# Receptances and half of the keys by F32R pieces in the time mixing, and VectorE steps moved at two stage ends

### Which function is being tuned?

```python
x = x + L0_xattn(layernorm(x), ctx, ctx, mask, ...)       # first attention
x = x + L0_attn(layernorm(x), ...)                        # time mixing, below
x = x + L0_ffn(layernorm(x), ...)                         # fp4 layer
x = x + L1_xattn(layernorm(x), ctx, ctx)                  # cross attention
x = x + L1_attn(layernorm(x), ...)                        # sparse attention
x = x + L1_ffn(layernorm(x), ...)                         # ternary layer

def _tmix_forward(x, ...):
    xx = shift(x) - x                                     # the token before, less this one
    xxx = x + xx * time_maa_x
    m = tanh(xxx @ time_maa_w1).reshape(b, t, 4, LORA_MIX)
    mw, mk, mv, mr = einsum('btfl,flc->fbtc', m, time_maa_w2)
    xw, xk, xv, xr = (x + xx * (maa + mf) for each of w, k, v, r)
    r, k, v = xr @ W_r, xk @ W_k, xv @ W_v                # 1024x512 @ 512x512 each
    w = exp(-exp(time_decay + tanh(xw @ time_decay_w1) @ time_decay_w2))
    y = _wkv6(r, k, v, w, time_faaaa)                     # scan over 64 tokens, heads of 64
    return (layernorm of y by heads * ln_w + ln_b) @ W_o
```

### Which lines change?

The receptances and the second half of the keys are computed from upper and lower pieces in F32R, twelve matmuls a product in place of four. ScalarE makes the upper pieces of `W_r`, `W_k` and the two mixes, VectorE the lower ones; the lower pieces lie over the fp32 originals, the upper ones over buffers that are free at that time, that of `W_r` over `W_o`, which is therefore loaded only after `r7`. `W_r` is loaded before `W_v`. At the end of the first attention three of the last five quantiser steps stand before the last heads; in the sparse stage the maxima of two tiles stand at step 19 in place of 21, and their rounding at 21 in place of behind the loop.

```diff
 # first attention, VectorE; quantising(b, s, lo, hi) does steps lo to hi of a slot
             magnitudes(LAST, 1)
+            quantising(LAST, 2, 0, 3)
             finish_heads(LAST)
-            quantising(LAST, 2)
+            quantising(LAST, 2, 3)
...
 # time mixing, DMA queue
         @block.sync
         def _(sp):
             loads(sp)
+            sp.wait_ge(proj_full, USE["r7"] + 1)
+            late_load(sp)                                  # W_o
...
 # time mixing, VectorE
+            def rest_of_weight():
+                dve.wait_ge(weight_upper, 1)
+                nc.vector.tensor_tensor(w.W_r_lower[:, :, :], w.W_r[:, :, :], w.W_r_upper[:, :, :].bitcast(F32),
+                                        ALU.subtract).then_inc(weight_lower, 1)
+            def rest_of_key_weight():                       # the same with W_k
+            def rest_of_key_mix(c):                         # the same with mixed[1][:, c, HALF:TOK]
+            def rest_of_mix(j):                             # the same with mixed[3], chunk and half of j
...
                 add_x(0, j)
                 shift(4 + j)
+            rest_of_weight()
+            for j in range(4):
+                rest_of_mix(j)
+            rest_of_key_weight()
             dve.wait_ge(lora_full, 2)
             for j in range(4, 8):
                 ...
                 value(j - 4)
+            for j in range(CH):
+                rest_of_key_mix(j)
+            for j in range(4, 8):
+                rest_of_mix(j)
...
 # time mixing, TensorE
+            def receptance(j):
+                c, tok = place(j)
+                cols = slice(c * P, (c + 1) * P)
+                pe.wait_ge(weight_lower, 1)
+                pe.wait_ge(r_lower, 4 * (j // CH) + 4)
+                pairs = []
+                for kc in range(CH):
+                    upper = upper_piece(j // CH * CH + kc)
+                    pairs += [(w.W_r_upper[:, kc, cols], upper), (w.W_r_lower[:, kc, cols], upper),
+                              (w.W_r_upper[:, kc, cols], w.r_lower[:, kc, tok])]
+                product(f"r{j}", pairs)
+            def late_key(j):                                # the same with W_k and k_upper, k_lower
...
-                turned_out("r", 3, w.W_r, j)                # r0 to r7
+                receptance(j)
-            turned_out("k", 1, w.W_k, 4)                    # k4 to k7
+            late_key(4)
...
 # time mixing, ScalarE
             for j in range(4):
                 key(j)
+                if j == 0:
+                    upper_weight()                          # copy of W_r, 128x2048
+            upper_mix(0)                                    # four copies, 128x512
             low_decay(0)
             lora_tanh(1)
+            upper_key_weight()                              # copy of W_k, 128x2048
             decay(0)
             for f in range(4):
                 act.wait_ge(mix_scaled[f], 4)
+            upper_key_mix()                                 # waits for all mixes, four copies
             for j in range(4):
                 receptance(j)
+            upper_mix(1)                                    # waits for r3, four copies
             low_decay(1)
...
 # the output products, TensorE: the wait for W_o
-            pe.wait_ge(w.product_loaded["o"], 16)
             products_of(2)
             products_of(3)
             turn(0)
             turn(1)
+            pe.wait_ge(w.product_loaded["o"], 16)
             out_product(0)
...
 # sparse stage, VectorE
                 if v == 19:
                     early_normalise()
+                    early_maxima()
                 if v == 21:
-                    early_maxima()
-            early_round()
+                    early_round()
```

More of the change, by code:

```diff
@@ L871, in add_out, with quantising @@
                 nc.vector.tensor_tensor(g.X[:, t, cols], g.X[:, t, cols], bank[:, 0:256], ALU.add).then_inc(x_done, 1)
-            def quantising(b, s):
+            def quantising(b, s, lo=0, hi=STEPS_A_SLOT):
                 it, k0 = b // 2, (b % 2 * 3 + s) * STEPS_A_SLOT
-                for k in range(k0, k0 + STEPS_A_SLOT):
+                for k in range(k0 + lo, k0 + hi):
                     i = k // Q_STEPS
@@ L1327, in loads @@
             sp.dma_start(w.decay_w2[part, :], d.ins['L0_attn_time_decay_w2']).then_inc(w.decay_loaded, 16)
-        for n, to in (("v", w.W_v), ("r", w.W_r), ("o", w.W_o)):
+        for n, to in (("r", w.W_r), ("v", w.W_v)):
             sp.dma_start(to[:, :, :], chunked(d.ins[f'L0_attn_W_{n}'])).then_inc(w.product_loaded[n], 16)
@@ L1331, in loads, with late_load @@
         sp.dma_start(w.diagonal[:, :], d.diagonal).then_inc(w.masks_loaded, 16)
-    return loads
+    def late_load(sp):
+        sp.dma_start(w.W_o[:, :, :], chunked(d.ins['L0_attn_W_o'])).then_inc(w.product_loaded["o"], 16)
+    return loads, late_load
 LEVELS = 7
@@ L1406, with time_mix @@
 USE = {name: n for n, name in enumerate(ORDER)}
-def time_mix(nc, g, w, loads):
+def time_mix(nc, g, w, loads, late_load):
     s = lambda n: g.sems.take(f"tmix_{n}")
@@ L1421, in time_mix @@
     heads = lambda ap: ap.rearrange("p (h n) -> p h n", n=WHD)
+    weight_upper, weight_lower, r_upper, r_lower = s("weight_upper"), s("weight_lower"), s("r_upper"), s("r_lower")
+    key_weight_upper, key_weight_lower, k_upper, k_lower = (s("key_weight_upper"), s("key_weight_lower"), s("k_upper"), s("k_lower"))
+    upper_piece = lambda j: w.r_upper[0][:, j, 0:512] if j < CH else w.r_upper[1][:, j - CH, :]
     mix_bank, bank_of = g.bank[0:4], lambda name: g.bank[4 + USE[name] % 4]
@@ L1503, in add_x @@
                                         ALU.add).then_inc(mix_done[f], 1)
+            def rest_of_weight():
[3 more added lines that the diff above has]
+            def rest_of_key_weight():
+                dve.wait_ge(key_weight_upper, 1)
+                nc.vector.tensor_tensor(w.W_k_lower[:, :, :], w.W_k[:, :, :], w.W_k_upper[:, :, :].bitcast(F32),
+                                        ALU.subtract).then_inc(key_weight_lower, 1)
+            def rest_of_key_mix(c):
+                dve.wait_ge(k_upper, c + 1)
+                nc.vector.tensor_tensor(w.k_lower[:, c, HALF:TOK], w.mixed[1][:, c, HALF:TOK], w.k_upper[c].bitcast(F32),
+                                        ALU.subtract).then_inc(k_lower, 1)
+            def rest_of_mix(j):
+                c, tok = place(j)
+                dve.wait_ge(r_upper, j + 1)
+                nc.vector.tensor_tensor(w.r_lower[:, c, tok], w.mixed[3][:, c, tok], upper_piece(j).bitcast(F32),
+                                        ALU.subtract).then_inc(r_lower, 1)
             def value(t):
@@ L1622, in turned_out @@
                 product(f"{name}{j}", [(weight[:, kc, c * P:(c + 1) * P], w.mixed[f][:, kc, tok]) for kc in range(CH)])
+            def late_key(j):
+                c, tok = place(j)
+                cols = slice(c * P, (c + 1) * P)
+                pe.wait_ge(key_weight_lower, 1)
+                pe.wait_ge(k_lower, CH)
+                pairs = []
+                for kc in range(CH):
+                    pairs += [(w.W_k_upper[:, kc, cols], w.k_upper[kc]), (w.W_k_lower[:, kc, cols], w.k_upper[kc]),
+                              (w.W_k_upper[:, kc, cols], w.k_lower[:, kc, tok])]
+                product(f"k{j}", pairs)
+            def receptance(j):
+                c, tok = place(j)
+                cols = slice(c * P, (c + 1) * P)
+                pe.wait_ge(weight_lower, 1)
+                pe.wait_ge(r_lower, 4 * (j // CH) + 4)
+                pairs = []
+                for kc in range(CH):
+                    upper = upper_piece(j // CH * CH + kc)
+                    pairs += [(w.W_r_upper[:, kc, cols], upper), (w.W_r_lower[:, kc, cols], upper),
+                              (w.W_r_upper[:, kc, cols], w.r_lower[:, kc, tok])]
+                product(f"r{j}", pairs)
             def value(t):
@@ L1706, in _ @@
                 value(j - 4)
-            pe.wait_ge(w.product_loaded["r"], 16)
             for j in range(4):
-                turned_out("r", 3, w.W_r, j)
+                receptance(j)
             low_decay(1)
-            turned_out("k", 1, w.W_k, 4)
+            late_key(4)
             products_of(0)
-            turned_out("k", 1, w.W_k, 5)
+            late_key(5)
             products_of(1)
-            turned_out("k", 1, w.W_k, 6)
-            turned_out("k", 1, w.W_k, 7)
+            late_key(6)
+            late_key(7)
             products_of(2)
             decay(1)
-            turned_out("r", 3, w.W_r, 4)
+            receptance(4)
             products_of(3)
-            turned_out("r", 3, w.W_r, 5)
-            turned_out("r", 3, w.W_r, 6)
+            receptance(5)
+            receptance(6)
             products_of(4)
-            turned_out("r", 3, w.W_r, 7)
+            receptance(7)
             products_of(5)
@@ L1763, in receptance, with upper_weight, upper_key_weight, upper_key_mix @@
```

(29 more changed lines are left out.)

### What does the profiler show before the change?

One profiled execution on the slowest core, in us unless ns is written; L12 is line 12 of the kernel. 1 busy time (PEld: TensorE's weight loads), 2 busy tenths in 40 slices (PEclk: granted clock), 3 DMA queues, 4 the chain that ended last, 5 costly groups with the idle time before them and its releaser, 6 DMA issues. The chain is left out here.

```text
span 1430.3 us, 31765 instructions
## 1 busy us (share of the span) xinstructions
PE 1326.4 (93%) x13487; PEld 929.5 (65%) x13498; DVE 1049.9 (73%) x2068; ACT 592.6 (41%) x1257; POOL 149.2 (10%) x106
## 2 busy tenths in 40 slices
PE   9999999999999999799989889999889898976898
PEld 5677777777777777434556668888756555565343
DVE  5477787777787888775677777867677787477787
ACT  2354444444444444221213432222378887244343
POOL 3200000000000000032000001010010000354620
PEclk9999999999999999899999999999999999978999
DMA  7243333434434433600003300000255562300000
GB/s 269 87 156 107 122 103 124 126 126 144 145 125 144 136 114 99 194 1 0 2 3 106 140 1 1 0 1 1 118 205 211 193 231 74 147 2 2 8 23 30
DMA packets 45961, 136.58 MB, mean 95 GB/s; under 512 B 10959, under 2 KB 11727, under 8 KB 39293
## 3 DMA queue, kind: packets, MB, share of 16 engines
q1 hardware_dynamic: 45820, 134.56, 27.3%
HBM read 117.47 MB, written 17.07 MB: 94 GB/s over the span
## 5 line engine op out<-in xcount | busy, mean ns | idle before, releaser
L777 ACT ACTIVATE l0x_prob<-l0x_prob,l0x_negmax 128x512 f32<-128x512 f32 x128 | 90.9, 712 | 175.5 <-DVE l0x_negmax L844 175.5
L635 PE MATMUL bank<-l0x_ctxT,l0x_upper_k 128*128 128x512 f32 x256 | 106.7, 417 | 1.3 <-PEq L311 1.3
L648 PE MATMUL bank<-l0x_upper_v,l0x_ctxT 128*128 128x512 f32 x256 | 104.7, 409 | 0.0
L650 PE MATMUL bank<-l0x_upper_v,l0x_ctxT_lower 128*128 128x512 f32 x256 | 100.8, 394 | 0.0
L637 PE MATMUL bank<-l0x_ctxT,l0x_lower_k 128*128 128x512 f32 x256 | 100.8, 394 | 0.0
L649 PE MATMUL bank<-l0x_lower_v,l0x_ctxT 128*128 128x512 f32 x256 | 100.6, 393 | 0.0
L636 PE MATMUL bank<-l0x_ctxT_lower,l0x_upper_k 128*128 128x512 f32 x256 | 100.4, 392 | 0.0
L1224 DVE CUSTOM_DVE_ANT_0 l1x_prob<-bank,l1x_zeros 128x512 f32<-128x512 f32 x128 | 80.8, 687 | 16.3 <-PE bank L1090 16.3
L1105 PE MATMUL bank<-ident,l1x_prob 128*128 128x128 f32 x512 | 79.7, 290 | 12.2 <-ACT l1x_prob L1175 9.3
L1175 ACT ACTIVATE l1x_prob<-l1x_prob,l1x_negmax 128x512 f32<-128x512 f32 x128 | 91.0, 714 | 0.0
L1105 PEld LDWEIGHTS bank<-ident,l1x_prob 128*128 128x128 f32 x512 | 56.2, 144 | 50.3 <-ACT l1x_prob L1175 41.4
(11 more groups left out here) (363 smaller groups left out, 3059.8 us busy)
## 6 DMA issues: line engine op xcount, KB each, us to landing
l0x_whole<-in_turned_context SPq DMA_DIRECT2D x16, 1024.0 KB, 5.4
l1x_KT<-in_turned_context SPq DMA_DIRECT2D x16, 1024.0 KB, 7.3
l1x_ctx<-in_ctx SPq DMA_DIRECT2D x16, 1024.0 KB, 4.9
fp_weight<-l0x_weight_piece SPq DMA_DIRECT2D x24, 352.0 KB, 4.7
f_raw<-fp_weight SPq DMA_DIRECT2D x3, 2816.0 KB, 18.5
l0x_abs_piece<-in_L_ffn_w_gate SPq DMA_DIRECT2D x16, 512.0 KB, 4.5
l0x_abs_piece<-in_L_ffn_w_up SPq DMA_DIRECT2D x16, 512.0 KB, 5.5
l0x_abs_piece<-in_L_ffn_w_down SPq DMA_DIRECT2D x16, 512.0 KB, 4.3
```

Source lines behind the costliest of these rows:

```text
L635: nc.tensor.matmul(bank[:, :], w.upper_k[:, kc, cols], c, start=kc == 0, stop=False)
L648: nc.tensor.matmul(bank[:, :], c, w.upper_v[:, kc, :], start=kc == 0, stop=False)
L650: last = nc.tensor.matmul(bank[:, :], c_lower, w.upper_v[:, kc, :], start=False, stop=kc == CH - 1)
L777: nc.scalar.activation(w.prob[r][:, :], w.prob[r][:, :], ACT.Exp, scale=-1.0, bias=w.negmax[:, p:p + 1], accum_out=w.rowsum[:, b % 2, p:p ...
```

### How long did it take before?

| what | before |
|---|---|
| median of three runs | 1424.08 us |
| the profiled execution, its own time | 1432.07 us |
| its span | 1430.3 us |
| mean granted TensorE clock | 0.974 |
| busy: TensorE matmul, VectorE, ScalarE, GpSimd | 93%, 73%, 41%, 10% |
| 657.6 to 697.0 us (first receptances to second keys): TensorE, VectorE, ScalarE busy | 39.40, 15.47, 8.49 of 39.40 us |

### What did the forecast say?

The prediction took TensorE to be what the others wait for in the time mixing. It summed 6.7 + 2.0 + 1.5 = 10.2 us, from 1424.1 to 1413.9 us, and predicted 1414 us, between 1408 and 1421.

### Faster or slower?

Change in run time: -0.79%.

Ten runs of the changed kernel had a median of 1418.1 us (1409.1 to 1420.92), ten of the kernel before 1424.35 us. Runs of one kernel lie up to 12 us apart, so the comparison goes by the ratio on record: 0.9921 (95% interval 0.9900 to 0.9941), which of 1424.35 us is 11.3 us less (8.4 to 14.2). The two medians alone lie 6.3 us apart, which is less than that interval allows, so the size of the gain is known only roughly. The forecast was 10.2 us less, at 1413.9 us.

The account below looks back on a forecast made before the run.

Parts of the forecast that it names:

- twelve products would gain 0.7 us each, 8.4 us: Time mixing: eight receptances and four keys, each twelve F32R matmuls at 0.23 us (2.76 us) instead of 3.47 us.
- the preparation would mostly fall into VectorE's holes: Time mixing: most piece-making fits VectorE's idle time, one hole 7.75 us; the key weight's pass waits for ScalarE's copy.
- the mixes would start 2 us late: Time mixing, second half: mixes start some 2 us late; TensorE has slack and loses about 1.2 us.
- VectorE's chain from level to level would eat 0.5 us: Later in the time mixing: VectorE's chain between levels costs perhaps another 0.5 us of the gain.
- the time mixing would gain 6.7 us in all: Time mixing in total: 8.4 us gained less 1.7 us lost, 6.7 us.
- three quantiser steps moved into a hole of VectorE would bring 2.0 us: End of the first attention: three steps move into the 2.03 us hole ahead of the last heads, saving 2.0 us.
- the rounding in the sparse stage would bring 1.5 us: End of the sparse stage: rounding of two tiles, about twice 0.76 us, moves to an earlier hole, saving 1.5 us.
- The way to the other side: Time mixing: TensorE waits for pieces, roughly 13 us each on VectorE and ScalarE; near 1438 us; slower by over 1%: 0.05.

Follow-up runs that it names:

- the time mixing's part alone: The changed kernel with both moves at the stage ends undone, F32R pieces kept; ratio 0.9952 (0.9935 to 0.9968) to the kernel before, 6.9 us less.
- the moves alone: The kernel before with only the quantiser steps and the sparse stage's maxima and rounding moved earlier; ratio 0.9966 (0.9945 to 0.9986), 4.9 us less.
- all six traces: One trace each: kernel before, changed kernel, changed without moves, before with only moves, changed with late keys fp32 (1426.69 us), changed without third piece product (1411.0 us).

### Why was the prediction right?

The main cause of the gain is TensorE's own time in the time mixing. A receptance or late key cost four fp32 matmuls of about 0.86 us (3.43 us a product, from the start of four of them to what followed) and costs twelve F32R matmuls of 0.235 us now (2.82 us). Where these products stand TensorE's own time is what counts, at full granted clock: with the third of the three piece products left out, the first four receptances got shorter by 0.237 us for each matmul gone. So the difference reaches the time: from the second half's first mixes to level 5 of the scan it took 84.92 us before and 79.05 us after, 5.87 us less. With the time mixing's part alone the whole kernel ran at 0.9952 of the time before (0.9935 to 0.9968). The Trainium skill, in FP8 and Floating Point Precision, section TensorE Precision Notes, says that true fp32 takes four passes through the array; this case agrees, with a ratio of 0.86 to 0.235, or 3.7.

- That twelve products would gain 0.7 us each, 8.4 us: the mechanism was right and the size a little high. Twelve products gained 2.48 + 4.97 = 7.45 us, 0.62 each, since twelve matmuls take 2.82 us and not 2.76, and the four fp32 matmuls took 3.43 and not 3.47 (the forecast divided a row's length, 13.90 us; from start to start it is 13.73).
- That the preparation would mostly fall into VectorE's holes, and that only the pass over the key weight, waiting for ScalarE's copy, would make the mixes late: right. With the keys' pieces taken out again the stretch went back from 23.93 to 22.36 us (22.35 before the change), and VectorE waited for TensorE there.
- That the mixes would start 2 us late and that TensorE, having slack there, would lose 1.2 us of it: the slack wasn't there. VectorE's mixes started 1.59 us later behind `lora(1)`, the product that opens the second half's mixes (8.27 instead of 6.68 us), and TensorE's next product behind them came 1.58 us later. The loss came out near the forecast because two errors went opposite ways: the delay was smaller than forecast, and all of it was lost.
- Of the four late keys that means 2.64 us gained in their products and 1.58 us lost in getting their weight ready, in these stretches.
- That VectorE's chain from level to level would eat 0.5 us: it took 0.16 us. It is close, though: with eight matmuls a product instead of twelve TensorE waited 1.08 us for it.
- That the time mixing would gain 6.7 us in all: 5.87 us.
- That three quantiser steps moved into a hole of VectorE would bring 2.0 us at the end of the first attention, VectorE being last there: 2.04 us with the moves alone. What comes last is the store of the weights that VectorE rounds behind the quantiser: the time mixing starts 3.38 us after that store is issued (at 580.92 us) in the kernel before and 3.39 us after it (at 578.78 us) in the changed one, and 3.38 or 3.39 us in all six traces, so an earlier end of the rounding is what counts. In the profiled execution of the changed kernel the gain was 1.82 us, since the rounding started 0.16 us later behind the quantiser, when the load of its piece had landed, and its first pass took 0.05 us longer. The output product of the last tokens ran at a low granted clock in that execution (0.68, 5.38 us instead of 3.69) and VectorE's last addition waited 1.06 us for it, but the store had been issued by then, and the wait cost nothing.
- That the rounding in the sparse stage would bring 1.5 us, "twice 0.76 us": 1.40 us, but the working was wrong and the size luck. The row of 0.76 us holds both tiles already (x2). What left the tail is that row and the scaling ahead of it, another row for both tiles (0.87 us), which the forecast didn't count; from the start of the scaling to the end of the rounding it is 1.54 us. Behind the barrier came another 0.5 to 0.6 us that wasn't forecast, as TensorE's clock was higher there.
- The way to the other side, TensorE waiting for the pieces one after the other, did not come about. A part of it did, at the key weight, for 1.58 us.

The forecast's terms measured 5.87 + 2.04 + 1.40 = 9.3 us, less than the 10.2 us forecast; the ratio says 11.3 us (8.4 to 14.2). What the forecast left out is the clock behind the barriers: 0.5 to 0.6 us at the ternary layer; 1.1 to 2.3 us from level 5 of the scan to the fp4 layer, in the three traces with the late keys in pieces against the three without; and perhaps 1 us at the start of the time mixing. With these the sum is 11 to 13 us, within the interval. So the number 1413.9 us is nearer to the measured time than its terms were: the terms fell short, and the clock made up for it. The share of the clock rests on single traces and isn't settled.

### What carries over to other kernels?

Where TensorE sets the pace, price a replacement by the distance between starts in a stretch that already runs the new form in the same kernel, not by the length of a record: 0.235 us against a recorded 0.40. A full busy share doesn't show that it sets the pace: with the mixes late TensorE read as busy for 23.76 of 23.93 us while it ran at VectorE's pace, and only leaving out matmuls and seeing the stretch shrink (0.237 us each) showed where its own time counts. Then look for the one preparation that depends on another engine late in the hole: five passes for the first half's receptances fitted for nothing, and the sixth, over the key weight, took back more than half of what its products gained (1.58 of 2.64 us), because VectorE waited 2.53 us for the copy that it needs. An earlier copy would seem to save that; it wasn't tried. Work moved from behind the last wait of a stage into a hole ahead of it was worth about its own length, here 2.04 and 1.40 us; the holes were there with every other engine's work in place. A row of a profile that is marked x2 holds both instructions already.

### What did the runs show of the hardware?

A shorter pause at a barrier went with a higher clock behind it. At the start of the ternary layer TensorE had been idle for 4.15 us in the two kernels without the move there, and the granted clock of the next 7 us was 0.62 and 0.59, a mixture of the levels 1.2 and 2.4 GHz. With the idle time down to 2.32 us it was 0.76 in three kernels and 1.00 in the fourth (the one with two piece products of three), and the first hidden product came at least 0.5 us sooner. The pause alone doesn't settle it, though: behind the time mixing's barrier the pause was 1.98 us in all six traces, and the granted clock of the next 5 us was 0.66 in three of them (the kernel before among them) and 1.00 in the others (the changed one among them). Granted clocks also go with the differences between executions: over the same 500 us of stages that the change leaves alone the six traces took 500.7 to 509.2 us, the two shortest at a mean granted clock of 0.97, the longest at 0.95.

The Trainium skill's page TensorE: Matmul & The Clock Gate, section Back-to-back issue gap, gives about 131 ns a matmul for a sustained stream of 512 columns with weight loads. In this kernel's F32R stream, where each matmul loads its own weights, it was 235 ns at full granted clock, and the measured price is the one to reckon with here.
